# Two of eight pairs of batches through the second layer as float16 parts, and a Z copy moved

## What was changed

The fifth and the seventh pair of batches (numbers 4 and 6) leave the float32 way. Their hidden values are kept as a float16 high part and a float16 low part, the weights too (made once by GpSimd), and TensorE forms high x high, high weight x low value and low weight x high value: six float16 matmuls per batch. For the first half of the channels GpSimd scales and shifts both pairs in place and VectorE takes the maximum with zero; for the second half ScalarE does the relu in place. VectorE writes the high parts, GpSimd the low parts. ScalarE's order of relus and of output copies changes with it. Apart from this, the last copy of Z to z_all moves behind the relus of the first half of the channels.

```diff
@@ -330,6 +330,11 @@
             return feats[:, 1 + p, 2 * i:2 * i + 2, h, j * (N // 2):(j + 1) * (N // 2)]
 
         y_full = s01[:, :, :, :].rearrange("p k t c -> p (k t c)").rearrange("p (q h n) -> p q h n", q=2, h=HT)
+        y_split = m_pow[:, 0:2].rearrange("p q h t m -> p q (h t m)").rearrange("p q (h k n) -> p q h k n", h=HT, k=2)
+        w2s = m_pow[:, 2].rearrange("p h t m -> p (h t m)")[:, 0:2 * HT * D].rearrange("p (k h d) -> p k h d", k=2, h=HT)
 
         y_fin = feats[:, 0:2].rearrange("p i b h n -> p (i b h n)").bitcast(F32).rearrange(
             "p (q j b c) -> p q j b c", q=PLACES, j=2, b=GB)
@@ -403,6 +408,13 @@
         bn_rstd = sem("bn_rstd")
         affine_ready = sem("affine_ready")
         y_full_ready = sem("y_full_ready")
+        w2_hi = sem("w2_hi")
+        w2_lo = sem("w2_lo")
+        y_scaled = sem("y_scaled")
+        y_cut0 = sem("y_cut0")
+        y_cut1 = sem("y_cut1")
+        y_part_hi = sem("y_part_hi")
+        y_part_lo = sem("y_part_lo")
         o_hi = sem("o_hi")
         o_saved = sem("o_saved")
         fin_stats = sem("fin_stats")
@@ -500,6 +512,14 @@
         EPS_OUT = EPS * (G_SCALE * X_SCALE) ** 2
         FIN_DONE = {p: max(n for n, step in enumerate(FIN_STEPS) if step[0] == p) + 1 for p in range(PAIRS)}
 
+        SPLIT_PAIRS = (4, 6)
+        WHOLE_PAIRS = tuple(p for p in range(PAIRS) if p not in SPLIT_PAIRS)
+        def cut(p, h):
+            return z_all[:, h, p * 2 * N:(p + 1) * 2 * N]
         def out_place(n, b):
 
 
@@ -639,9 +659,35 @@
                 x_sums(g + 1)
             group(G - 1, False)
 
+            pool.tensor_copy(w2s[:, 0], w2t[:, :, :]).then_inc(w2_hi, 1)
+            pool.wait_ge(w2_hi, 1)
+            pool.tensor_tensor(w2s[:, 1], w2t[:, :, :], w2s[:, 0], ALU.subtract).then_inc(w2_lo, 1)
             for h in range(HT):
                 pool.wait_ge(bn_var, h + 1)
                 pool.tensor_tensor(bnw[:, 1, h:h + 1], bnw[:, 0, h:h + 1], half[:, 0:1], ALU.pow).then_inc(bn_rstd, 1)
+            def cut_first(k, p):
+                pool.tensor_scalar(cut(p, 0), cut(p, 0), bnw[:, 4, 0:1], bnw[:, 5, 0:1], ALU.mult,
+                                   ALU.add).then_inc(y_scaled, 1)
+            def part_low(k, p, h):
+                pool.wait_ge(y_part_hi, HT * k + h + 1)
+                pool.tensor_tensor(y_split[:, k % 2, h, 1], cut(p, h), y_split[:, k % 2, h, 0],
+                                   ALU.subtract).then_inc(y_part_lo, 1)
+            pool.wait_ge(affine_ready, 1)
+            for k, p in enumerate(SPLIT_PAIRS):
+                g, left = p * 2 // GB, ACT_PER - (GB * HT - 2)
+                pool.wait_ge(act_read, ACT_SETUP + g * ACT_PER + left if g == G - 1 else ACT_SETUP + (g + 1) * ACT_PER)
+                cut_first(k, p)
+            for k, p in enumerate(SPLIT_PAIRS):
+                for h in range(HT):
+                    part_low(k, p, h)
             pool.wait_ge(bn_var, HT + 1)
             pool.tensor_tensor(bnw[:, 1, 0:1], bnw[:, 0, 0:1], half[:, 0:1], ALU.pow).then_inc(bn_rstd, 1)
             for n, (p, (a, e)) in enumerate(FIN_STEPS):
@@ -819,7 +865,8 @@
                         act.wait_ge(x_loaded, g * (16 * GB) + 32 * GB)
                         x_high()
                     hi_of(f"agg{b}", agg[:, b, 0, :], 1.0 / L_SCALE)
-                for n, (b, h, k) in enumerate(Z_LAST if last else Z_TURNS):
+                for n, (b, h, k) in enumerate(Z_LAST[:-1] if last else Z_TURNS):
                     act.wait_ge(bank_read if last else matmuls_done, u0 + (G_READ if last else G_NTH)["z0"] + n)
                     act.activation(z_all[:, h, bass.ds(g * (GB * N) + b * N, N)], banks[:, k, :],
                                    ACT.Copy).then_inc(act_read, 1)
@@ -834,13 +881,14 @@
 
 
             def relu(p, h, a, e):
-                return act.activation(y_full[:, p % 2, h, a:e], z_all[:, h, p * 2 * N + a:p * 2 * N + e], ACT.Relu,
+                return act.activation(y_full[:, WHOLE_PAIRS.index(p) % 2, h, a:e], z_all[:, h, p * 2 * N + a:p * 2 * N + e], ACT.Relu,
                                       scale=bnw[:, 4, h:h + 1], bias=bnw[:, 5, h:h + 1])
 
             def hidden(p):
 
-                if p >= 2:
-                    act.wait_ge(matmuls_done, U_OUT + 2 * (p - 2) + 2)
+                i = WHOLE_PAIRS.index(p)
+                if i >= 2:
+                    act.wait_ge(matmuls_done, U_OUT + 2 * WHOLE_PAIRS[i - 2] + 2)
                 for h in range(HT):
                     relu(p, h, 0, 2 * N).then_inc(y_full_ready, 2)
 
@@ -849,7 +897,7 @@
                 act.wait_ge(bank_read, U_OUT + 2 * p + 2)
                 act.activation(o_split[:, p, 0, :], out_banks(p), ACT.Copy, scale=X_SCALE / Z_SCALE).then_inc(o_hi, 1)
 
-            act.wait_ge(act_read, ACT_SETUP + G * ACT_PER)
+            act.wait_ge(act_read, ACT_SETUP + G * ACT_PER - 1)
             act.wait_ge(affine_ready, 1)
 
             for h in range(HT):
@@ -857,10 +905,28 @@
                 for b in range(2):
                     relu(0, h, b * N, (b + 1) * N).then_inc(y_full_ready, 1)
                 relu(1, h, 0, 2 * N).then_inc(y_full_ready, 2)
-            for p in range(2, PAIRS):
-                hidden(p)
-                out_high(p - 2)
-            out_high(PAIRS - 2)
+                if h == 0:
+                    act.wait_ge(bank_read, U_OUT)
+                    b_last, h_last, k_last = Z_LAST[-1]
+                    act.activation(z_all[:, h_last, ((G - 1) * GB + b_last) * N:((G - 1) * GB + b_last + 1) * N],
+                                   banks[:, k_last, :], ACT.Copy).then_inc(act_read, 1)
+            act.wait_ge(act_read, ACT_SETUP + G * ACT_PER)
+            def cut_second(p):
+                act.activation(cut(p, 1), cut(p, 1), ACT.Relu, scale=bnw[:, 4, 1:2],
+                               bias=bnw[:, 5, 1:2]).then_inc(y_cut1, 1)
+            hidden(2)
+            hidden(3)
+            cut_second(4)
+            out_high(0)
+            hidden(5)
+            out_high(1)
+            cut_second(6)
+            out_high(2)
+            hidden(7)
+            for p in range(3, PAIRS - 1):
+                out_high(p)
             out_high(PAIRS - 1)
 
             act.wait_ge(rows_in_psum, 1)
@@ -1370,11 +1436,26 @@
 
             dve.tensor_scalar(centred[:], ident[:], -1.0 / D, None, ALU.add)
             dve.memset(shift_rows, 0.0)
+            def part_high(k, h):
+                p = SPLIT_PAIRS[k]
+                if k >= 2:
+                    dve.wait_ge(matmuls_done, U_OUT + 2 * SPLIT_PAIRS[k - 2] + 2)
+                if h == 0:
+                    dve.wait_ge(y_scaled, k + 1)
+                    dve.tensor_scalar(cut(p, 0), cut(p, 0), 0.0, None, ALU.max).then_inc(y_cut0, 1)
+                dve.wait_ge((y_cut0, y_cut1)[h], k + 1)
+                dve.tensor_copy(y_split[:, k % 2, h, 0], cut(p, h)).then_inc(y_part_hi, 1)
+            part_high(0, 0)
             for n in range(2):
                 out_stats(n)
             for p in range(1, PAIRS - 1):
                 for n in (2 * p, 2 * p + 1):
                     out_stats(n)
+                if 2 <= p <= 4:
+                    part_high((p - 1) // HT, (p - 1) % HT)
                 out_low(p - 1)
                 if 2 * p + 2 == EARLY:
                     dve.wait_ge(bank_read, U_OUT + EARLY)
@@ -1838,7 +1919,6 @@
                     pe.matmul(banks[:, NB - 1, :], ident16[:], ahat[:, 0, 0, :], start=True, stop=True)
 
             keep_warm(9)
-            pe.wait_ge(act_read, ACT_SETUP + G * ACT_PER)
 
 
             for h in range(HT):
@@ -1850,16 +1930,29 @@
                     if h == HT - 1:
                         mm.then_inc(matmuls_done, 1)
 
+            pe.wait_ge(act_read, ACT_SETUP + G * ACT_PER)
             for n in range(4, B):
                 p = n // 2
                 if n % 2 == 0 and p >= PLACES:
 
                     pe.wait_ge(o_saved, p - PLACES + 1)
+                if p in SPLIT_PAIRS:
+                    q = SPLIT_PAIRS.index(p)
+                    pe.wait_ge(w2_lo, 1)
+                    for i, (part, h, k) in enumerate(((0, 0, 0), (0, 0, 1), (0, 1, 0), (0, 1, 1), (1, 0, 0), (1, 1, 0))):
+                        if n % 2 == 0 and k == 0:
+                            pe.wait_ge(y_part_lo if part else y_part_hi, q * HT + h + 1)
+                        mm = pe.matmul(banks[:, (HALF + n) % NB, :], w2s[:, k, h, :],
+                                       y_split[:, q % 2, h, part, n % 2 * N:(n % 2 + 1) * N], start=(i == 0),
+                                       stop=(i == 5))
+                    mm.then_inc(matmuls_done, 1)
+                    continue
+                i = WHOLE_PAIRS.index(p)
                 for h in range(HT):
                     if n % 2 == 0:
-                        pe.wait_ge(y_full_ready, p * 2 * HT + 2 * (h + 1))
+                        pe.wait_ge(y_full_ready, i * 2 * HT + 2 * (h + 1))
                     mm = pe.matmul(banks[:, (HALF + n) % NB, :], w2t[:, h, :],
```

(2 more changed lines are left out.)

## What the kernel has to compute

```python
def layer(features):                       # second network layer, after the graph steps
    agg = einsum('nm,bmd->bnd', A_hat, features)
    x = agg.reshape(-1, d)                 # 16 batches x 512 nodes, d = 128
    h = relu(batchnorm(x @ W1.T + b1, g1, be1))      # 256 hidden channels
    out = batchnorm(h @ W2.T + b2, g2, be2)          # 128 channels
    return out.reshape(b, n, -1)
x = layernorm(x + L0(x, adj, ...))         # eight Euler steps of a graph ODE
x = layernorm(x + layer(x))
```

## Where the time went without the edit

| what | value |
|---|---|
| time, median of 3 runs | 415.61 us (415.55 to 415.77) |
| the profiled execution's own time | 415.7 us |
| its span on the core | 413.9 us |
| mean granted clock of TensorE | 0.996 of full |
| TensorE busy with matmuls | 402.3 us, 97% |
| VectorE busy | 314.7 us, 76% |
| ScalarE busy | 212.5 us, 51% |
| GpSimd busy | 161.6 us, 39% |

### One profiled run, no edit

How to read it: one execution, slowest core, us unless ns; L and a number is a source line. 1 busy time by engine, 2 the same in 40 slices (tenths; PEclk the granted TensorE clock), 3 DMA queues, 4 the chain that set the end, 5 groups by cost and what they waited for, 6 DMA issues and landing times.

```text
span 413.9 us, 9422 instructions
## 1 busy us (share of the span) xinstructions
PE 402.3 (97%) x3834; PEld 300.7 (73%) x3834; DVE 314.7 (76%) x810; ACT 212.5 (51%) x421; POOL 161.6 (39%) x163
## 2 busy tenths in 40 slices
PE   8999999999999999999999999999999999899991
PEld 5555549999468999964899998468999954344671
DVE  6986788999595677786768588596668767478984
ACT  6544645533892331269534033982322277897385
POOL 1008845453643622255364123544522261000374
PEclk9999999999999999999999999999999999999998
DMA  5520000003061000302700003080000005700067
GB/s 179 121 45 2 1 0 3 2 2 103 1 180 26 2 2 2 101 4 89 116 2 2 3 2 103 0 205 0 3 2 2 2 1 202 306 0 0 2 201 207
DMA packets 35928, 23.01 MB, mean 56 GB/s; under 512 B 17312, under 2 KB 34351, under 8 KB 34863
## 3 DMA queue, kind: packets, MB, share of 16 engines
q1 hardware_dynamic: 35460, 22.23, 19.1%
q10 hardware_dynamic: 426, 0.20, 0.2%
HBM read 9.84 MB, written 8.39 MB: 44 GB/s over the span
## 4 chain that ended last, share of the span: by engine, by line
PE 94%; DVE 2%; ACT 2%; issue 1%; POOL 0%; ACTq 0%
PE banks L1445 23%; PE banks L1446 23%; PE banks L1447 22%; PE banks L1810 7%; PE banks L1861 5%; PE banks L1815 3%; PE banks L1875 2%; PE banks L1848 2%; ACT feats L871 1%; PE banks L1867 1%; DVE stats L1332 1%; PE banks L1457 1%; PE banks L1493 1%; PE banks L1888 0%; PE banks L1558 0%
## 5 line engine op out<-in xcount | busy, mean ns | idle before, releaser
L1445 PE MATMUL banks<-coef,feats 128*128 128x128 f16 x576 | 97.1, 219 | 0.0
L1446 PE MATMUL banks<-coef,feats 128*128 128x128 f16 x576 | 97.1, 219 | 0.0
L1447 PE MATMUL banks<-coef,feats 128*128 128x128 f16 x576 | 97.1, 219 | 0.0
L592 POOL TENSOR_TENSOR s_x<-s,s_x 128x512 f16<-128x512 f32 x24 | 31.0, 1293 | 73.4 <-ACT s_x L779 50.1
L1445 PEld LDWEIGHTS banks<-coef,feats 128*128 128x128 f16 x576 | 56.4, 98 | 0.2
L1446 PEld LDWEIGHTS banks<-coef,feats 128*128 128x128 f16 x576 | 56.4, 98 | 0.1
L1447 PEld LDWEIGHTS banks<-coef,feats 128*128 128x128 f16 x576 | 56.4, 98 | 0.0
L812 ACT ACTIVATE s<-s,shift,rstd 128x128 f32<-128x128 f32 x64 | 27.9, 482 | 38.4 <-POOL shift L563 38.3
L1156 DVE SCALAR_TENSOR_TENSOR s<-banks,s 128x512 f32<-128x512 f32 x64 | 42.2, 687 | 7.0 <-PE banks L1447 6.1
L610 POOL TENSOR_TENSOR feats<-x_all,feats 128x512 f16<-128x512 f32 x24 | 27.5, 1158 | 31.1 <-ACT feats L765 30.7
L1156 DVE SCALAR_TENSOR_TENSOR x_all<-banks,x_all 128x512 f32<-128x512 f32 x42 | 27.7, 689 | 13.7 <-PE banks L1447 13.3
(11 more groups left out here) (278 smaller groups left out, 1078.4 us busy)
## 6 DMA issues: line engine op xcount, KB each, us to landing
s<-in_x SPq DMA_DIRECT2D x16, 256.0 KB, 3.8
x_kept<-s_x SPq DMA_DIRECT2D x4, 1024.0 KB, 4.5
x_all<-x_kept SPq DMA_DIRECT2D x4, 1024.0 KB, 8.7
out<-feats SPq DMA_DIRECT2D x15, 256.0 KB, 2.8
z_all<-in_adj SPq DMA_DIRECT2D x4, 256.0 KB, 3.5
z_all<-in_L_gnn_W SPq DMA_DIRECT2D x2, 128.0 KB, 3.7
out<-feats ACTq DMA_DIRECT2D x1, 128.0 KB, 3.1
out<-feats SPq DMA_DIRECT2D x1, 128.0 KB, 3.5
```

The source lines that it names most:

```text
L592: pool.tensor_tensor(split_block(q, 1), blocks[q], split_block(q, 0), ALU.subtract).then_inc(b_lo, 1)
L1445: pe.matmul(dst, sta[0], mov[0], start=first, stop=False)
L1446: pe.matmul(dst, sta[0], mov[1], start=False, stop=False)
L1447: return pe.matmul(dst, sta[1], mov[0], start=False, stop=last)
```

## A guess before measuring

The prediction took TensorE to bound the stretch before the change and VectorE to set its end after: 3.0 + 3.2 - 2.8 = 3.4 us more, giving 419.0 us, range 417.3 to 421.0.

## Timing with the edit

The edit cost 0.58% of the run time.

The changed kernel takes 418.32 us (median of 6 runs, 417.65 to 418.60), the kernel before 415.58 us in the same session. The ratio is 1.0058, 95% interval 1.0048 to 1.0068: about 2.4 us slower by the ratio. The two medians lie 2.7 us apart, and so do the spans of the profiled executions, 416.6 and 413.9 us.

What follows compares the result with a forecast made beforehand.

Steps and rivals of the forecast that it cites:

- The late first low part: VectorE's first low part, waiting for ScalarE's first output copy (ending near 365.6 us), was to come 3.0 us later.
- The work added to VectorE: Behind VectorE's first low part, a maximum and three copies were to add 0.8 us each, 3.2 us together.
- The waits that absorb it: VectorE's waiting between 362.64 and 382.53 us was to absorb about 2.8 us of the delay and added work.
- the wait: TensorE, ready for the fifth pair near 367.3 us, was to get its last operand near 371.3 us.
- the second one: In the second layer, TensorE was to wait at the seventh pair as at the fifth; no separate size given.
- The terms of the saving: On TensorE, a split batch was to take 1.30 us instead of 1.74; four batches save 1.7 us.
- The 413.4 us: Strongest opposite case: parts ready, VectorE keeping pace, TensorE's 1.7 and 0.45 us savings stand; faster given 0.05.
- earlier start of TensorE: Moving the last Z copy from ahead of the first relu was to start TensorE about 0.45 us earlier.

## Review

### Why the prediction was right, and where steps of it missed

**The main cause.** The kernel became about 2.4 us slower (ratio 1.0058) because ScalarE's new order puts its first copy of output behind the relus of the third and the fourth pair and half of the fifth. VectorE, which works in program order, stood still for 4.37 us ahead of its first low part, and had hardly a wait left behind it to make that up. With ScalarE's old order alone put back, everything else of the change kept, the kernel took 416.02 us, ratio 1.0006 (0.9997 to 1.0015) to the 415.82 us of the kernel before measured beside it: 2.2 of the 2.4 us were gone. The order need not cost this by itself: the work added to VectorE fills waits that could have made it up, and with the new order kept and half of that work left out, GpSimd's second-half low parts with it, 0.9 us came back.

**The late first low part: right.** The prediction put the end of ScalarE's first output copy near 365.6 us of the span, and VectorE's first low part 3.0 us later than before. The copy ended at 365.81, and the low part started 3.21 us later. About 0.15 us of this lies ahead of the change, in an earlier stretch of that execution.

**The work added to VectorE: mis-sized.** One maximum and three copies of 1,024 columns were taken at 0.8 us each, 3.2 us together. They measured 0.68 us each, 2.73 us busy. The 0.8 stood in no row: the nearest was 1.22 us, for an operation that also reads PSUM, while these read one operand from SBUF and write SBUF. The Trainium skill, page "VectorE: DVE Perf Modes", section "Mode 2×_2P — use both read ports for one tensor", says that an operation with one SBUF source can give two results a cycle in float32 too. The trace agrees: 0.68 us against 1.22 us for the same 1,024 columns.

**The waits that absorb it: nearly right, and something left out.** About 2.8 us of waiting were to absorb part of this. The prediction's own 16.8 us of work in 19.9 leave 3.1 us, and it does not say why it took 2.8. VectorE's waits behind its first low part fell from 3.14 to 0.55 us, 2.59 us. What the prediction did not count is that instructions that follow each other without a wait overlap: two statistics back to back take 1.28 us, where single ones take 0.69 to 0.70. Durations and waits of this stretch added up, less its length, the overlap grew from about 0.9 to about 1.5 us, which is most of the remainder of 0.65 us. The sum then is 3.21 + 2.73 - 2.59 - 0.65 = 2.70 us, the difference between the ends of the last statistics, 382.53 and 385.23. The prediction said 3.4 us and 419.0 us; 418.32 us was measured. The miss is in the size of the added work and in this overlap; that the start came 0.21 us later than taken, and that 0.21 us less waiting was absorbed, made it smaller by chance.

**TensorE: the wait was right, its price and the second one were not.** The fifth pair was to get its last operand near 371.3 us; GpSimd finished it at 371.08. The seventh pair was to wait alike, and did not: TensorE had become so late that its twelve matmuls ran without a wait from 377.77 us, and the last low part, ready at 377.90, came ahead of the sixth of them, which is the first to read it. Not foreseen at all was the clock. After waits of 0.65 and 1.39 us within 3.5 us the granted clock was 0.52, and seven float16 matmuls took 3.10 us, where they take 1.68 us at the full clock. All of this cost little, since VectorE waited only 0.55 us for it: with the longer wait taken away (a matmul reads the first half's low part instead of the second's) and the full clock back, the kernel took 417.81 us, ratio 1.0049 (1.0035 to 1.0063).

**Why six matmuls for four did not pay.** The terms of the saving were right: 1.30 us were taken for a split batch's six float16 matmuls in place of 1.74 us. With the old order of ScalarE and without the second half's parts, the fifth pair's twelve took 2.59 us from their start (367.66 us) to that of the next product (370.25 us). In the changed kernel TensorE started the second layer 0.46 us earlier once the 0.15 us ahead of the change is taken off. But VectorE and ScalarE have to bring the parts. In that same run, where the first half's parts are read twice, the kernel took 414.28 us, ratio 0.9966 (0.9954 to 0.9978). With the old order and all parts it was level with the kernel before, and with the new order and without the second half's parts it still took 417.37 us, ratio 1.0037 (1.0025 to 1.0050). So the order made the kernel slower, and the added work on VectorE, with GpSimd's behind it, is what keeps the saving of TensorE from showing once the order is mended. Their two shares were not told apart, since both were left out together. The 413.4 us that the prediction gave for parts at hand and a VectorE that keeps pace was not reached: in that run TensorE's last float32 product ended 1.89 us earlier than before, but VectorE, without a wait from 367.86 us on, ended its last statistics only 1.39 us earlier.

What stays open: the moved Z copy was not timed by itself; only its earlier start of TensorE was read from the trace. No run leaves out all the work added to VectorE under the new order; how much the late copy would cost without that work is therefore not shown.

### What to carry to other kernels

When work moves from the bound engine to others, write down the new order of each engine in time, with the durations of the rows, and look for the first instruction that now waits for something put behind unrelated work; a busy share of 76% says nothing of this. An engine that has spare time in short waits can take added work only if it isn't made late first: the 3.1 us of waits that VectorE had to spare are no more than its late start of 3.2 us took. A stall on the chain of waits is worth only what the engine behind it really waited, here 0.55 us, where a wait of 1.39 us and 1.42 us of slower matmuls stood on the chain.

### What the runs showed of the hardware that was not expected

TensorE's clock fell to its lower level behind two short waits: 0.65 and 1.39 us, with 0.82 us of work between them, were followed by a stretch with a granted clock of 0.52, from 371.13 to 374.10 us. With ScalarE's old order a single wait of 0.80 us there left it at 1.00, as the row of that kernel's stretch shows:

```profile
367.00:374.00 7.00, 6.20 (x21) 2.61 (x20) 6.97 (x11) 5.50 (x6) 4.31 (x3) 1.00 0.00 0
```

VectorE and GpSimd hindered each other at operations from SBUF to SBUF. In the timeline of the changed kernel the first copy to float16 ran beside GpSimd's second scaling:

```profile
353.51 3.14 POOL L672 TENSOR_SCALAR z_all<-z_all,bnw 128x1024 f32<-128x1024 f32 x2
...
355.04 0.62 DVE L1447 TENSOR_SCALAR z_all<-z_all 128x1024 f32<-128x1024 f32 x1
...
355.70 1.49 DVE L1449 CAST m_pow<-z_all 128x1024 f16<-128x1024 f32 x1
```

It took 1.49 us where the later three took 0.68, and ended 0.54 us after GpSimd's scaling, which ended at 356.65. The Trainium skill, page "SBUF — State Buffer", section "Who interferes with whom", says that the two engines share a pair of ports, and that where a VectorE copy, cast or scalar operation uses both, the engine that issues first holds the pair for its whole instruction while the other stands still. The end of the copy at 357.19, a little less than a copy's length after the scaling, agrees. GpSimd was the slower one too: the first of its two scalings took 1.20 us and the second, during which VectorE's maximum ran in 0.62 us, 1.96 us. By the records that scaling had started 0.33 us before the maximum, which by the rule should then have stood still; times on GpSimd are rough, and no run here decides this. All this cost nothing here, as VectorE had 1.01 us to spare before its first statistics.
